# The last step of four layer norms moved from VectorE to ScalarE, with a bias from GpSimd and new engine orders

## The edit

The apply of norms 0, 1, 2 and 4 is done by ScalarE as Identity(scale * x + bias), with rstd as scale and a new tile nb = -mean * rstd as bias. GpSimd makes nb in two tensor_scalar operations of one column each, after the power, for all five norms (norm 3 does not use it). The signals of a norm are merged: sums_ready counts stats and aggregates, powers_ready counts ve, rstd and nb. ScalarE's apply of norm 1 waits for norm 2's input of the graph before, and VectorE's "mix" in stream "d" waits for norm 4 of the graph before, since c_n and c_o5 are one buffer. Norm 3 keeps its own form on VectorE. The places of nearly all steps in the table are new on all engines; of the table only the "out" and "norm" lines are shown (columns: step, index, then TensorE, VectorE, ScalarE, GpSimd, SyncE; streams a, b, d in order).

```diff
-        ("out", 0, 211, 154, 146, 205, None),
-        ("norm", 0, None, 237, None, None, None),
-        ("norm1", 0, None, 319, None, None, None),
-        ("out", 0, 404, 341, None, 318, None),
-        ("norm2", 0, None, 356, None, None, None),
-        ("norm3", 0, None, 553, None, 523, None),
-        ("norm4", 0, None, 555, None, None, 504),
+        ("out", 0, 213, 151, 126, 206, None),
+        ("norm", 0, None, None, 219, None, None),
+        ("norm1", 0, None, None, 311, None, None),
+        ("out", 0, 405, 342, None, 318, None),
+        ("norm2", 0, None, None, 348, None, None),
+        ("norm3", 0, None, 553, None, 522, None),
+        ("norm4", 0, None, None, 555, None, 504),
...
-    assert not overtaken(DVE, "mix", "norm4") and not overtaken(DVE, "scores", "norm3")
+    assert not overtaken(DVE, "scores", "norm3")
...
-                self.stats_ready = signal(f"{name}_stats_ready")
-                self.mv_ready = signal(f"{name}_mv_ready")
-                self.ve_ready = signal(f"{name}_ve_ready")
-                self.rstd_ready = signal(f"{name}_rstd_ready")
+                self.nb = sb(f"{name}_nb", [P, NC])
+                self.sums_ready = signal(f"{name}_sums_ready", 2)
+                self.powers_ready = signal(f"{name}_powers_ready", 3)
...
+            def norm_apply(n, g, src, dst, *free):
+
+                act.wait_ge(n.powers_ready.sem, n.powers_ready.at(g))
+                for sig, value in free:
+                    act.wait_ge(sig.sem, value)
+                for m in range(NC):
+                    last = act.activation(dst[:, m, :], src[:, m, :], ACT.Identity, bias=n.nb[:, m:m + 1], scale=n.rstd[:, m:m + 1])
+                last.then_inc(n.done.sem, 1)
+
+            def a_norm(g, _):
+                norm_apply(n0, g, a_y, x1, (bxT_in, bxT_in.at(g, -1)), (b_res_set, b_res_set.at(g, -1)))
+
+            def b_norm1(g, _):
+                norm_apply(n1, g, b_y, x2, (n2.in_ready, n2.in_ready.at(g, -1)))
+
+            def b_norm2(g, _):
+
+                norm_apply(n2, g, b_y2, x3, (cxT_in, cxT_in.at(g, -1)), (c_res_set, c_res_set.at(g, -1)))
+
+            def d_norm4(g, _):
+                norm_apply(n4, g, c_n, c_out, (stored, stored.at(g, -1)))
+
             run(act, SCALAR, {
+                ("a", "norm"): a_norm, ("b", "norm1"): b_norm1, ("b", "norm2"): b_norm2, ("d", "norm4"): d_norm4,
...
-                last.then_inc(n.stats_ready.sem, 1)
-                wait_apart(dve, (n.stats_ready, n.stats_ready.at(g)))
+                last.then_inc(n.sums_ready.sem, 1)
+                wait_apart(dve, (n.sums_ready, n.sums_ready.at(g, 0)))
                 for m in range(NC):
                     last = dve.bn_aggr(n.mv[:, m, :], n.stats[:, m, :])
-                last.then_inc(n.mv_ready.sem, 1)
-
-            def norm_apply(n, g, src, dst, *free):
-
-                dve.wait_ge(n.rstd_ready.sem, n.rstd_ready.at(g))
-                for sig, value in free:
-                    dve.wait_ge(sig.sem, value)
-                for m in range(NC):
-                    last = dve.tensor_scalar(dst[:, m, :], src[:, m, :], n.mv[:, m, 0:1], n.rstd[:, m:m + 1],
-                                             ALU.subtract, ALU.mult)
-                last.then_inc(n.done.sem, 1)
...
+                dve.wait_ge(n4.done.sem, n4.done.at(g, -1))
...
-                dve.wait_ge(n3.mv_ready.sem, n3.mv_ready.at(g))
+                dve.wait_ge(n3.sums_ready.sem, n3.sums_ready.at(g))
...
-                dve.wait_ge(n3.rstd_ready.sem, n3.rstd_ready.at(g))
+                dve.wait_ge(n3.powers_ready.sem, n3.powers_ready.at(g, 1))
...
             def power(n):
                 def step(g, _):
-                    pool.wait_ge(n.mv_ready.sem, n.mv_ready.at(g))
-                    pool.tensor_tensor(n.ve[:], n.mv[:, :, 1], eps[:], ALU.add).then_inc(n.ve_ready.sem, 1)
-                    pool.wait_ge(n.ve_ready.sem, n.ve_ready.at(g))
-                    pool.tensor_tensor(n.rstd[:], n.ve[:], minus_half[:], ALU.pow).then_inc(n.rstd_ready.sem, 1)
+                    pool.wait_ge(n.sums_ready.sem, n.sums_ready.at(g))
+                    pool.tensor_tensor(n.ve[:], n.mv[:, :, 1], eps[:], ALU.add).then_inc(n.powers_ready.sem, 1)
+                    pool.wait_ge(n.powers_ready.sem, n.powers_ready.at(g, 0))
+                    pool.tensor_tensor(n.rstd[:], n.ve[:], minus_half[:], ALU.pow).then_inc(n.powers_ready.sem, 1)
+                    wait_apart(pool, (n.powers_ready, n.powers_ready.at(g, 1)))
+                    for m in range(NC):
+                        last = pool.tensor_scalar(n.nb[:, m:m + 1], n.mv[:, m, 0:1], n.rstd[:, m:m + 1], -1.0, ALU.mult, ALU.mult)
+                    last.then_inc(n.powers_ready.sem, 1)
                 return step
 
```

More of the change, by code:

```diff
@@ L52 @@
     "a": [
[L53 to L63, removed]
+        ("x", 0, None, None, 0, 1, 3),
@@ L64 @@
+        ("q", 0, 34, 14, 8, None, 0),
+        ("k", 0, 41, 21, 18, None, 1),
+        ("v", 0, 49, None, 28, None, None),
+        ("scores", 0, 100, 31, 33, None, None),
+        ("scores", 1, 102, 33, 36, None, None),
+        ("normalise", 0, None, 36, None, 14, None),
+        ("scores", 2, 104, 37, 38, None, None),
+        ("normalise", 1, None, 40, None, 16, None),
+        ("turn", 0, 107, None, 37, None, None),
+        ("scores", 3, 106, 41, 42, None, None),
         ("normalise", 2, None, 45, None, 17, None),
-        ("turn", 1, 110, None, 110, None, None),
@@ L66 @@
-        ("scores", 4, 113, 49, 114, None, None),
+        ("turn", 1, 111, None, 41, None, None),
+        ("scores", 4, 110, 46, 46, None, None),
         ("normalise", 3, None, 47, None, 19, None),
[L68 to L73, removed]
@@ L84 @@
-        ("norm", 0, None, 237, None, None, None),
+        ("turn", 2, 116, None, 45, None, None),
+        ("scores", 5, 115, 49, 49, None, None),
+        ("normalise", 4, None, 52, None, 23, None),
+        ("turn", 3, 119, None, 50, None, None),
+        ("scores", 6, 118, 100, 104, None, None),
+        ("normalise", 5, None, 55, None, 100, None),
+        ("turn", 4, 128, None, 102, None, None),
+        ("mix", 0, 123, None, None, 113, 202),
+        ("scores", 7, 124, 104, 105, None, None),
@@ L85 @@
+        ("normalise", 6, None, 110, None, 103, None),
+        ("turn", 5, 131, None, 106, None, None),
+        ("normalise", 7, None, 112, None, 105, None),
+        ("turn", 6, 136, None, 110, None, None),
+        ("turn", 7, 139, None, 114, None, None),
+        ("mix", 1, 147, None, None, None, None),
+        ("out", 0, 213, 151, 126, 206, None),
+        ("norm", 0, None, None, 219, None, None),
     ],
     "b": [
-        ("x", 0, 309, 246, 308, 221, None),
-        ("z", 0, 315, 257, 317, None, None),
@@ L89 @@
-        ("z", 1, 322, 303, 320, None, None),
-        ("near", 0, 335, 315, None, 307, None),
-        ("norm1", 0, None, 319, None, None, None),
-        ("x2", 0, None, None, None, None, None),
[L93 to L96, removed]
-        ("out", 0, 404, 341, None, 318, None),
-        ("norm2", 0, None, 356, None, None, None),
+        ("x", 0, 312, 248, 243, 220, None),
@@ new lines @@
+        ("z", 0, 317, 254, 247, None, None),
+        ("z", 1, 322, 303, 253, None, None),
+        ("near", 0, 330, 309, None, 304, None),
+        ("norm1", 0, None, None, 311, None, None),
+        ("x2", 0, None, None, None, None, None),
+        ("f", 0, None, 316, 317, 307, None),
+        ("scores", 0, 343, 323, 322, None, None),
+        ("turn", 0, 352, 334, 329, None, None),
+        ("mix", 0, 401, None, 334, None, None),
+        ("out", 0, 405, 342, None, 318, None),
+        ("norm2", 0, None, None, 348, None, None),
@@ L99 @@
     ],
     "c": [
[L101 to L124, removed]
+        ("x", 0, 421, 402, 351, None, None),
+        ("f", 0, 425, 405, 354, None, None),
+        ("f1", 0, 429, 407, None, 402, None),
+        ("wh", 0, 427, 408, 401, None, None),
+        ("wh", 1, 433, 413, 407, None, None),
+        ("wh", 2, 438, 418, 413, None, None),
+        ("wh", 3, 442, 426, 423, None, None),
@@ new lines @@
+        ("scores", 0, 432, 411, 412, None, None),
+        ("scores", 1, 437, 415, 415, None, None),
+        ("normalise", 0, None, 419, None, 408, None),
+        ("scores", 2, 446, 425, 425, None, None),
+        ("normalise", 1, None, 422, None, 409, None),
+        ("turn", 0, 444, 424, 421, None, None),
+        ("scores", 3, 451, 427, 430, None, None),
+        ("normalise", 2, None, 428, None, 411, None),
+        ("turn", 1, 450, 429, 427, None, None),
+        ("mix", 0, 454, 432, 431, None, None),
@@ L125 @@
+        ("normalise", 3, None, 438, None, 415, None),
+        ("turn", 2, 455, 435, 432, None, None),
+        ("mix", 1, 503, 439, 435, None, None),
+        ("turn", 3, 508, 443, 439, None, None),
+        ("mix", 2, 509, 444, 440, None, None),
+        ("mix", 3, 514, 450, 444, None, None),
+        ("join", 0, 520, 501, 452, 421, None),
     ],
     "d": [
```

(25 more changed lines are left out.)

18 lines of the change are left out of this document (1 added, 17 removed).

## The computation

```python
def _layernorm(x, axis=-1, eps=1e-05):
    m = jnp.mean(x, axis=axis, keepdims=True)
    v = jnp.var(x, axis=axis, keepdims=True)
    return (x - m) / jnp.sqrt(v + eps)
...
    x = _layernorm(x + _L0_gnn_ref(x, adj, ...), axis=-1)   # 8-head masked attention
    x = _layernorm(x + _L1_gnn_ref(x, adj, ...), axis=-1)   # degree-weighted sum over neighbours
    x = _layernorm(x + _L2_gnn_ref(x, adj, ...), axis=-1)   # one-head graph attention
    x = _layernorm(x + _L3_gnn_ref(x, adj, ...), axis=-1)   # 4-head graph attention, one head, FFN, inner norm
    return x
```

## Baseline

| | before |
|---|---|
| median of 2 runs | 1813.76 us (1812.53 to 1814.99) |
| the profiled execution's own time | 1813.79 us |
| its span | 1812.0 us |
| TensorE matmuls busy | 1694.4 us (94%), 11024 |
| VectorE busy | 1464.8 us (81%), 5056 |
| ScalarE busy | 1210.1 us (67%), 3372 |
| GpSimd busy | 976.8 us (54%), 1647 |
| mean granted TensorE clock | 0.964 of full speed |
| chain of work that ended last | TensorE 88%, VectorE 6%, ScalarE 2% |

### One profiled run, no edit

The page is one execution under the profiler, slowest core; times in us unless marked ns, Lnnn a source line. Parts: engine busy times, 40 slices in busy tenths (PEclk is TensorE's granted clock), DMA queues, the critical chain, the costliest instruction groups (busy, mean ns, idle before and its releaser), DMA issues.

```text
span 1812.0 us, 39168 instructions
## 1 busy us (share of the span) xinstructions
PE 1694.4 (94%) x11024; PEld 1481.9 (82%) x11024; DVE 1464.8 (81%) x5056; ACT 1210.1 (67%) x3372; POOL 976.8 (54%) x1647
## 2 busy tenths in 40 slices
PE   5567999999999999999999999999999999999875
PEld 4445889888888889888888888888888888887763
DVE  4455788888888888888888888888888888888753
ACT  4434678777777778767777778777777778765541
POOL 2243466556655566556655566566655566554331
PEclk7678999999999999999999999999999999999987
DMA  6211111222111111222111112222111112100000
GB/s 212 53 47 45 39 47 46 52 52 52 44 39 39 44 48 47 52 52 52 43 39 39 41 48 50 52 52 52 42 39 41 41 46 52 47 13 7 7 7 12
DMA packets 69736, 82.97 MB, mean 46 GB/s; under 512 B 14784, under 2 KB 44864, under 8 KB 69568
## 3 DMA queue, kind: packets, MB, share of 16 engines
q1 hardware_dynamic: 69120, 81.72, 17.5%
q10 hardware_dynamic: 576, 0.79, 0.2%
HBM read 23.73 MB, written 8.39 MB: 18 GB/s over the span
## 4 chain that ended last, share of the span: by engine, by line
PE 88%; DVE 6%; ACT 2%; issue 2%; SPq 1%; POOL 1%; DMA 1%; DVEq 0%; POOLq 0%; ACTq 0%
PE bk_cm L468 10%; PE bk_cm L546 9%; PE bk_d L459 9%; PE bk_b L459 6%; PE bk_at L452 6%; PE bk_d L647 6%; PE bk_cm L647 6%; PE bk_as L468 5%; PE bk_b L546 5%; PE bk_as L509 4%; PE bk_ct L452 3%; PE bk_ao L527 3%; PE bk_ao L459 3%; PE bk_at L468 3%; PE bk_d L452 2%
## 5 line engine op out<-in xcount | busy, mean ns | idle before, releaser
L1276 POOL TENSOR_SCALAR a_p<-a_p,a_inv 128x256 f32<-128x256 f32 x512 | 283.8, 566 | 177.8 <-DVE a_inv L1038 177.7
L1024 DVE CUSTOM_DVE_ANT_0 a_s<-bk_as,neg 128x256 f32<-128x256 f32 x512 | 196.2, 420 | 135.1 <-PE bk_as L509 105.7
L762 ACT ACTIVATE a_p<-a_s,a_max 128x256 f32<-128x256 f32 x512 | 255.6, 503 | 31.9 <-DVE a_max L1024 23.5
L1276 POOL TENSOR_SCALAR c_p<-c_p,c_inv 128x256 f32<-128x256 f32 x256 | 132.1, 527 | 247.1 <-DVE c_inv L1144 247.1
L452 PE MATMUL bk_at<-ident,a_p 128*128 128x128 f32 x1024 | 159.5, 279 | 14.8 <-ACT a_pT L734 9.6
L734 ACT ACTIVATE a_pT<-bk_at 128x512 f32<-128x512 f32 x256 | 151.8, 593 | 30.6 <-PE bk_at L452 28.4
L1286 POOL TENSOR_SCALAR c_nf<-neg,c_f 128x256 f32<-128x256 f32 x256 | 137.6, 551 | 58.3 <-DVE c_f L1129 58.3
L734 ACT ACTIVATE x3T_h<-bk_cs 128x512 fp32r<-128x512 f32 x32 | 19.2, 599 | 222.7 <-PE bk_cs L452 222.7
L776 ACT ACTIVATE c_p<-c_s,c_nm 128x256 f32<-128x256 f32 x320 | 159.8, 506 | 4.1 <-DVE c_s L1092 4.1
L468 PE MATMUL bk_cm<-c_pT_h,wh_h 128*128 128x256 f32 x512 | 152.5, 298 | 7.2 <-DVE c_hT L1153 7.2
L509 PE MATMUL bk_as<-a_ks,a_qs 96*128 96x256 f32 x512 | 124.8, 327 | 35.9 <-DMA a_ks<-a_kl 13.5
(11 more groups left out here) (205 smaller groups left out, 5564.5 us busy)
## 6 DMA issues: line engine op xcount, KB each, us to landing
a_qs<-a_qh SPq DMA_DIRECT2D x256, 64.0 KB, 2.0
a_ks<-a_kh SPq DMA_DIRECT2D x248, 64.0 KB, 2.0
a_xT<-in_xT_dram SPq DMA_DIRECT2D x32, 256.0 KB, 2.7
a_x<-in_x_dram SPq DMA_DIRECT2D x32, 256.0 KB, 2.9
a_qs<-a_ql SPq DMA_DIRECT2D x128, 64.0 KB, 2.0
out_dram<-c_out SPq DMA_DIRECT2D x32, 256.0 KB, 2.2
a_ks<-a_kl SPq DMA_DIRECT2D x124, 64.0 KB, 2.0
c_hT<-in_a_dram SPq DMA_DIRECT2D x1, 1024.0 KB, 8.2
```

The lines of the kernel that those rows point to most:

```text
L762: last = act.activation(a_p[:, h % 2, m, :], a_s[:, h % 2, m, :], ACT.Exp, bias=a_max[:, h % 2, m:m + 1], scale=-1.0, accum_out=a_sum[:, h ...
L1024: last = dve.tensor_tensor_reduce(a_s[:, h % 2, m, :], bk_as[:, m, :], neg[:, m, :], -SCALE, HUGE, ALU.add, ALU.min, a_max[:, h % 2, m:m + 1])
L1276: last = pool.tensor_scalar(p[:, m, :], p[:, m, :], inv[:, m:m + 1], 1.0, ALU.mult, ALU.mult)
```

## A guess before measuring

The prediction took TensorE to bound the kernel between the ramps; there +10 us for longer norms and 13 us given back by VectorE made -3 us, with -1 to -2 us for the orders: 1809 us, range 1793 to 1824 us.

## On the chip

Run time went up by 1.7%.

| | before | after |
|---|---|---|
| median | 1813.76 us (1812.53 to 1814.99) | 1845.55 us (1844.78 to 1846.31) |
| span of the profiled execution | 1812.0 us | 1844.3 us |
| first transposes of x3 at | 169.2 us | 174.3 us |
| third transposes of x3 at | 271.3 us | 281.8 us |
| one graph in the steady stretch | 51.00 us | 51.79 us |

The ratio is 1.0174 (95% interval 1.0156 to 1.0192): about 31.6 us longer.

A forecast was written before the change was run, and what follows sets the result against it.

The forecast's parts named there:

- The steady stretch: From 300 to 1500 us: TensorE's 51.1 us a graph sets the time, the change adds only some tenths of a microsecond, either way.
- The forecast of the loads: Steady stretch, per graph: VectorE from 44.8 to 41.5 us, ScalarE from 37.3 to 41.3, GpSimd from 30.5 to 32.7.
- Some tenths: Steady stretch: the new orders shift each graph by some tenths of a microsecond, either way.
- The new orders: Changed orders of the engines' steps: allowed another -1 to -2 us on the total.
- Each norm longer by 0.6 to 0.7 us: Norms in the ramps: two bias operations (0.44 us) and two slower applies (0.18 us) lengthen each norm.
- The ramps: Fill and drain, some eight iterations: longer norms cost +10 us, relief of VectorE gives back 13 us, sum -3 us.
- The first half: Ramps: two longer norms on the chain in each of some eight iterations cost +10 us.
- The 13 us: Ramps: VectorE is relieved of 3.3 us an iteration; with half on the chain, eight iterations give back 13 us.
- The way to the other side (1850 us): ScalarE waits in its order for a norm's bias, holding TensorE 1.2 us in all 32 graphs; slower by over 2%: 0.03.

## Review

### Why the prediction was wrong

The forecast was 1809 us with a range up to 1824 us; the kernel took 1845.55 us, 31.6 more than before. The main cause is that with the change two chains end just in time in front of a TensorE that had no slack: SyncE's DMAs that stack queries and keys for the scores, and a run of work on GpSimd that now holds two biases and ends in a_p, which TensorE transposes. With the kernel changed in both places at once, one sixth of the DMAs that stack queries and keys left out and no bias made by GpSimd, it took 1814.26 us, 1.0007 of the time before (0.9995 to 1.0019). The first kernel with the same DMAs left out took 0.9956, so the comparison like for like leaves 0.51% of 1.74%. Taken in this order, the DMAs first, the stacking chain accounts for about 10 us, the bias for about 12, and about 9 us stay open. The split depends on the order: the bias alone, with all DMAs in place, gave 0.25% or 4.5 us. Of the 0.78 us that a graph was longer, the two together explain about 0.47, the rest being what the kernel without both still has above the first kernel with the same DMAs left out (51.40 against 51.09 us).

**The steady stretch: TensorE is busy for 1199.86 of 1200 us and the other engines stay below its 51.1 us a graph, so nothing beyond some tenths of a microsecond a graph is expected.** This is the step that failed, in its size and in what it was drawn from. The forecast of the loads was good: ScalarE came to 41.2 us a graph (41.3 forecast), VectorE to 42.4 (41.5), GpSimd to 31.9 (32.7). Nobody ran out of capacity. But a graph took 51.79 us in place of 51.00, and 0.78 us in each of 25 graphs is 19.4 us of the 32.3 us by which the span grew. "Some tenths" was written and then not multiplied: even 0.3 us is 10 us over the run, outside what the sum kept for it. And full load was read as protection. Here it was the opposite: TensorE had no idle time in which a late input could be made up. The lateness hardly showed as idle time. TensorE stayed busy 99.7% while it got through 108 matmuls fewer in 1200 us.

**The new orders: -1 to -2 us.** They could not be taken as a small term beside the move. The move of norms 0, 1 and 2 alone, in the old orders, took 1876.55 us (+3.6%), with ScalarE standing 5.88 us a graph for the tile c_res and TensorE then 0.84 us for ScalarE. The new orders alone, with the applies left on VectorE, took 1938.97 us (+6.9%). Each by itself costs tens of microseconds and both together 31.6: the two don't add up, so neither has a price of its own. One thing that the orders did is plain in the trace: TensorE comes to the first scores 18.47 us after the query projection, where it was 20.55 us, while SyncE still issues 24 DMAs in 15.1 us between them. The last one used to land 0.87 us before TensorE took it up, and now TensorE starts 0.09 us behind it in every graph. With four of the 24 left out the changed kernel fell by 1.00%, the kernel before by 0.44%.

**Each norm longer by 0.6 to 0.7 us, 0.44 of it for the two bias operations.** The mechanism was right, the size low. The two operations cost 0.50 us, and GpSimd stands 0.21 us ahead of them for its own power, so 0.71 us. ScalarE's pair of applies takes 1.09 us (593 ns on average, where I had taken the 503 ns of the exponential) against about 0.8 us of VectorE's. A norm is longer by about 1.0 us. The Trainium skill, "ScalarE: Activation LUTs", section "What ACT_TABLE_LOAD costs", gives 280 ns and 0.833 ns a column with the bias as a pointer, and 93 ns more for a further such pointer; by that an estimate for this apply is 586 ns, and 493 for the exponential, which has one pointer. The trace agrees: 593 and 498.

**The ramps: +10 us for the longer norms, and 13 us given back by VectorE.** The first half came: up to the third transposes of x3 the kernel lost 10.5 us. That the number fits is luck in part: with the DMAs cut and no bias made the fill is as short as that of the first kernel with the same DMAs cut (the third transposes come at 261.6 and 261.4 us), though ScalarE's longer applies are still there, so the loss belongs to the two chains. The 13 us did not come, and this is the second term that was mis-sized: the last three intervals are 1.6 us shorter and the end behind them is 2.9 us longer, 1.3 us lost in place of 13 gained. Even with both chains cut the drain gains 5.5 us in the intervals and loses 2.8 at the end.

**The way to the other side (1850 us): ScalarE waits in its order for a bias and holds TensorE by 1.2 us a graph.** Near in time, and by another way. ScalarE's waits for a bias ahead of its applies are 17.8 us in the whole run. Its long waits there, 4.21 us a graph, are for c_res, and soon behind them it stands again for TensorE, so they seem to cost little. The bias counts on GpSimd, where two of them, 1.42 us, lie in a run of 12 us that ends in TensorE's transposes of a_p. In the same run two operations that meet a pass of VectorE, a_xT_l and the add of a norm, are an estimated 1.0 us longer than before (1.76 against 1.29 us, 0.70 against 0.20); what that costs was not tested by itself. The bias's part could not be seen in the pace by taking the bias away alone: then the kernel took 1838.34 us with the pace still at 51.79 us. From 500 to 1300 us the weight loads' 8.7 us of waiting for a_p went, and at the scores, which need the last stacking DMA, their waits grew from 6.9 to 12.2 us and the matmuls' from nothing listed to 2.7. Only with a sixth of those DMAs cut too did the same edit bring the pace from 51.70 to 51.40.

**What stays open** is about 0.3 us a graph, 9 us. With both chains cut, the trace shows TensorE's weight loads waiting 0.3 to 0.4 us a graph each for ScalarE's copies c_s and a_pT, and 0.2 us for wh_l; the first kernel had no such rows. That ScalarE is late because of its four added steps is likely, but was not shown, nor was it told apart from the new order of TensorE and ScalarE: with the last norm's apply cut to one column the kernel became slower, 1864.81 us, and with both chains cut as well it was 1828.05 us against 1814.26. Both runs brought in the same kind of cost: an operation of VectorE that meets GpSimd's a_xT_l is stretched, in the first a pass from 0.68 to 1.87 us, in the second a two-column operation from 0.16 to 1.15 us, and TensorE then waits longer for wh_l, which VectorE makes behind it. In the second, a_xT_l begins 0.43 us earlier because ScalarE's copy behind the shorter applies does; in the first its start has moved by 0.01 us only. So they say nothing on ScalarE's load.

### What to carry to other kernels

Where one engine is busy 99.9%, do not ask whether the others have room; ask for each of its inputs how long before its use it is ready, in the kernel before and in the new order, and multiply what is missing by the number of iterations. Measure such a pipeline from marker to marker, as busy time hides the loss. And when an experiment that takes a suspected cost away leaves the pace unchanged to the hundredth, look whether the wait has only moved to another input, and take away that chain too before acquitting the first.

### What the runs showed of the hardware that was not expected

- Tiny operations on GpSimd are not cheap: in the changed kernel a 128x1 tensor_scalar takes 286 ns on average (median 265), the 128x2 add 196 ns in the median and the 128x2 power 712 on average, and 0.21 us pass between the power and the first bias. The add's mean is 379 ns, against 220 before, because 57 of its 160 executions take 0.5 to 0.73 us; the one shown runs beside a pass of VectorE.
- An operation of VectorE can be stretched by one of GpSimd, or the reverse. VectorE's c_s pass (128x512, scalar_tensor_tensor) took 0.68 us in the changed kernel, where GpSimd's a_xT_l, begun 0.08 us after it, took 1.76 us; with norm 4 cut to one column the pass took 1.87 us and a_xT_l 1.29. A two-column operation can be the one that is held: c_nm took 1.15 us in place of 0.16 and ended with a_xT_l. The Trainium skill, "SBUF — State Buffer", section "🔬 SBUF: two separate sides", tells of a pair of ports that VectorE and GpSimd share and that one of them holds alone while the other waits. The traces agree with it. Which of the two is held can't be told from recorded starts that lie this near: the pass of 1.87 us is recorded 0.04 us ahead of a_xT_l, the one of 0.68 us 0.08 us ahead.
- SyncE needs 0.63 us for each DMA of 64 KB that it issues, back to back, and the data are there about 2.0 us after the issue: 24 of them are a chain of 16.6 us from the first issue to the last landing, though the DMA engines are busy only 38% of the time while such a chain runs (kernel before, 1046 to 1064 us) and 18% over the steady stretch.
